# Language-model tower on one core: GpSimd's additions ordered behind the next batch's angles and waves, which move one tile ahead

## The diff under test

VectorE starts the angles of the next batch ahead of tile 0, reduces them at tile 0, bounds them at tile 1 and makes the waves at tile 4; ScalarE takes the sines at tile 3 and TensorE turns the waves at tile 5. GpSimd issues the eight gathers of a batch together and then makes the eight additions: the first waits for the next batch's angles, the fourth for its waves. The value bias is spread and multiplied ahead of batch 0's angles and waves. One of the twelve leads (number 7) comes into the loop, and those behind it move up by one.

```diff
@@ constants
-           (8, 2): ((4, 2, 4),), (8, 3): ((5, 0, 2),), (8, 4): ((5, 2, 4),), (8, 5): ((6, 0, 2),), (8, 6): ((6, 2, 4),)}
+           (8, 2): ((4, 2, 4),), (8, 3): ((5, 0, 2),), (8, 4): ((5, 2, 4),), (8, 5): ((6, 0, 2),),
+           (8, 6): ((6, 2, 4),), (8, 7): ((7, 0, 4),)}
+ADDED_BEFORE_WAVES = 3
@@ gpsimd
-                for t in range(NT):
-                    if b + 2 < NB:
+                if b + 2 < NB:
+                    for t in range(NT):
                         gather(b + 2, t)
-                    if b > 0:
+                if b > 0:
+                    for t in range(NT):
+                        if b + 1 < NB and t == 0:
+                            pool.wait_ge(angles_done, b + 2)
+                        if b + 1 < NB and t == ADDED_BEFORE_WAVES:
+                            pool.wait_ge(waves_done, b + 2)
                         add_output_bias(b - 1, t)
@@ vector
             split_bias()
+            spread_v_b()
             start_angles(0)
             reduce_angles(0)
             bound_angles(0)
             make_waves(0)
-            spread_v_b()
             finish_output_bias()
             for b in range(NB):
+                if b + 1 < NB:
+                    start_angles(b + 1)
                 for t in range(NT):
                     take_hidden(b, t)
...
                     if t == 1 and b > 0:
                         invert_deviation(b - 1)
                     if b + 1 < NB:
+                        if t == 0:
+                            reduce_angles(b + 1)
                         if t == 1:
-                            start_angles(b + 1)
-                        if t == 2:
-                            reduce_angles(b + 1)
-                        if t == 3:
                             bound_angles(b + 1)
-                        if t == 5:
+                        if t == 4:
                             make_waves(b + 1)
@@ scalar
-                        if t == 4:
+                        if t == 3:
                             take_sines(b + 1)
...
-                if n == MAXIMA_TURNED_BEFORE:
+                if n == MAXIMA_TURNED_BEFORE + 1:
                     take_row_shift()
                 take_lead(n)
@@ tensor
+            turn_v_b()
             turn_waves(0)
-            turn_v_b()
...
-                    if t == 6 and b + 1 < NB:
+                    if t == 5 and b + 1 < NB:
                         turn_waves(b + 1)
...
                 row_scores(k)
-                lead(k, 0, DC)
+                if k + 1 < N_GROUPS:
+                    lead(k + 1, 0, DC)
```

## The program it belongs to

```python
# embedding, per token: theta, then sin and cos, then one projection
theta = 2.0 * jnp.pi * freq * t[None, :, None] + phase      # 64 frequencies a token
sin_c = amp * jnp.sin(theta)
cos_c = amp * jnp.cos(theta)
wave_repr = jnp.concatenate([sin_c, cos_c], axis=-1)
embedded = jnp.einsum('btf,df->btd', wave_repr, W_proj) + b_proj
h = embedded + token_bias[token_ids]                        # 512 wide
# attention on _layernorm(h); it ends in  ... @ o_w.T + o_b, added to h
# then the experts on the second layer norm, added to h
```

## Baseline

| what | value |
|---|---|
| time, median of 3 runs | 3479.42 us (3475.38 to 3488.59) |
| the profiled execution: its time, its span | 3491.25 us, 3489.5 us |
| TensorE matmul busy, whole span | 3194.3 us (92%) |
| VectorE, ScalarE, GpSimd busy, whole span | 2106.6 us (60%), 1214.2 us (35%), 1670.0 us (48%) |
| start of line 418 (waves) of three successive batches | 73.31, 100.61, 127.95 us |
| TensorE matmul busy in 120 to 150 us, granted clock | 19.84 of 30 us, 0.83 |
| DMA in 120 to 150 us and in 150 to 180 us | 75% busy at 268 GB/s, 96% at 372 GB/s |

### One profiled run, no edit

The page is one execution under the profiler, slowest core; times in us unless marked ns, Lnnn a source line. Parts: engine busy times, 40 slices in busy tenths (PEclk is TensorE's granted clock), DMA queues, the critical chain, the costliest instruction groups (busy, mean ns, idle before and its releaser), DMA issues. The chain is left out here.

```text
span 3489.5 us, 61645 instructions
## 1 busy us (share of the span) xinstructions
PE 3194.3 (92%) x20358; PEld 1656.6 (47%) x20366; DVE 2106.6 (60%) x5862; ACT 1214.2 (35%) x2823; POOL 1670.0 (48%) x924
## 2 busy tenths in 40 slices
PE   4678999999999999999999999999999998787997
PEld 2344434444444444444444444444444443365775
DVE  6864444566656665666466646664666467674554
ACT  3763333333324333333333333333333333321111
POOL 5741544355545554555455545553555356553332
PEclk9899999999999999999999999999999999888999
DMA  5865100121211010100110010001010100206996
GB/s 174 307 242 173 49 31 28 34 77 58 73 51 57 16 32 31 41 20 26 39 37 16 23 49 31 20 17 56 16 37 14 58 16 13 79 7 199 259 255 146
DMA packets 123825, 253.64 MB, mean 73 GB/s; under 512 B 38844, under 2 KB 41532, under 8 KB 121072
## 3 DMA queue, kind: packets, MB, share of 16 engines
q1 hardware_dynamic: 79456, 200.37, 17.1%
q0 software_dynamic: 44048, 49.26, 5.5%
HBM read 144.61 MB, written 202.16 MB: 99 GB/s over the span
## 5 line engine op out<-in xcount | busy, mean ns | idle before, releaser
L1170 POOL TENSOR_TENSOR a_first_probs<-a_first_probs,a_probs 128x2048 f32<-128x2048 f32 (+2 forms) x256 | 951.0, 3715 | 802.4 <-ACT a_probs L1250 784.4
L1410 DVE CUSTOM_DVE_ANT_0 a_spread<-a_ps_ring,a_work 128x128 bf16<-128x128 f32 (+1 forms) x1488 | 753.8, 554 | 763.7 <-PE a_ps_ring L1746 759.7
L1250 ACT ACTIVATE a_probs<-a_ps_ring 128x512 f32<-128x512 f32 (+3 forms) x1280 | 507.6, 474 | 367.8 <-PE a_ps_ring L1778 261.8
L1181 POOL DMA_INDIRECT d_slots<-a_rows,a_place_i x349 | 347.8, 997 | 79.6 <-issue 71.8
L1177 POOL TENSOR_TENSOR a_attn_t<-a_attn_t,a_sum_inv 128x512 f32<-128x512 f32 x64 | 81.9, 1280 | 501.2 <-DVE a_sum_inv L1425 501.2
L1768 PE MATMUL a_ps_ring<-a_k_t,a_q_t 32*128 32x512 f32 (+3 forms) x1536 | 219.4, 536 | 52.0 <-DVE a_row_max L1410 37.7
L1768 PE MATMUL a_ps_ring<-a_heads 32*128 32x512 f32 (+3 forms) x1536 | 213.2, 532 | 36.6 <-DVE a_row_max L1410 25.9
L1250 ACT ACTIVATE a_first_probs<-a_ps_ring 128x512 f32<-128x512 f32 x256 | 135.8, 606 | 302.7 <-PE a_ps_ring L1778 277.6
L1730 PEld LDWEIGHTS a_ps_dense<-a_v_w,a_work 128*128 128x128 f32 x1920 | 218.9, 192 | 33.2 <-issue 33.2
L1425 DVE RECIPROCAL a_sum_inv<-a_sum_inv 128x128 f32<-128x128 f32 x256 | 229.6, 928 | 4.3 <-ACT a_sum_inv L1269 4.3
L1734 PE MATMUL a_ps_dense<-a_work,a_k_w 128*128 128x512 f32 x480 | 222.0, 605 | 9.1 <-ACT a_spread L1285 9.1
(11 more groups left out here) (323 smaller groups left out, 5048.9 us busy)
## 6 DMA issues: line engine op xcount, KB each, us to landing
d_normed_t<-e_normed_t SPq DMA_DIRECT2D x7, 2048.0 KB, 12.7
a_work<-d_normed_t SPq DMA_DIRECT2D x7, 2048.0 KB, 7.9
a_hidden<-d_hidden SPq DMA_DIRECT2D x56, 256.0 KB, 2.7
out<-a_hidden SPq DMA_DIRECT2D x56, 256.0 KB, 2.0
d_slots<-a_rows SPq DMA_DIRECT2D x32, 408.8 KB, 5.3
x_rows<-d_slots SPq DMA_DIRECT2D x32, 408.8 KB, 5.6
d_hidden<-e_hidden SPq DMA_DIRECT2D x5, 2048.0 KB
x_w_gate<-w_gate SPq DMA_DIRECT2D x16, 512.0 KB, 6.3
```

The lines of the kernel that those rows point to most:

```text
L1170: nc.gpsimd.tensor_tensor(total_of, total_of, probs_of(m)[:, :, 0:width], ALU.add).then_inc(added, 1)
L1181: nc.gpsimd.indirect_dma_start(slot_rows, bass.IndirectOffsetOnAxis(ap=place_i[:, j, choice:choice + 1], axis=0), rows[:, j, :], None, bou ...
L1250: nc.scalar.activation(probs_of(m)[:, h, 0:width], score_bank(m, h)[:, 0:width], ACT.Exp).then_inc(exp_done, 1)
L1410: nc.vector.tensor_tensor_reduce(unused[:, (HG * k + h) % N_UNUSED, 0:width], row_bank(k, h)[:, 0:width], decay[:, at:at + width], 1.0, NE ...
```

## On the chip

The edit saved 0.54% of the run time.

| | before | after |
|---|---|---|
| time, median of 7 runs each | 3483.58 us (3475.38 to 3488.59) | 3464.73 us (3455.69 to 3466.31) |
| ratio, 95% interval | | 0.9946 [0.9929, 0.9964] |
| the profiled execution: its time, its span | 3491.25, 3489.5 us | 3466.19, 3464.4 us |
| TensorE matmul busy, whole span | 3194.3 us | 3191.1 us |
| VectorE busy, whole span | 2106.6 us | 2079.6 us |

The kernel became 18.85 us faster by the medians. The interval lies clear of 1, and it contains the bound of half a per cent. Only VectorE's busy time changed much: 27.0 us less for the same 5862 instructions.

What follows compares the result with a forecast made beforehand. TensorE bounds the whole program, but a loop through VectorE's angles, ScalarE's sines, the waves and next tiles paces the embedding. 24 - 6 + 4 + 3 = 25 us, unchanged by later stages, gives 3454 us, range 3438 to 3469.

Steps and rivals of the forecast that it cites:

- The stretch: Embedding, VectorE's angles: GpSimd's additions lengthen lines 397 and 405; with them behind, ScalarE's 4.03 us wait goes, 24 us in six batches.
- The give-back by the late reciprocal: Embedding batches: the deviation's reciprocal stands behind the angles' start and reduction, so ScalarE scales later, some 1 us a batch, -6 us.
- The worth of the earlier places: Embedding batches: angles start earlier, which with the additions behind them ends ScalarE's wait for angles; no size of its own.
- slower case: Embedding batches: delayed reciprocal holds ScalarE, bunched gathers and late stores hold DMA, losing more than the additions gave; about 3492 us.
- The start: Start of embedding: VectorE idles 6.68 us until the value bias is multiplied; doing that earlier saves 4 us.
- The first projection that moved into the loop: Embedding loop: the lead moved into it fills idle TensorE, 2 to 4 us, counted as 3 in the sum.

## Looking back

### Why the forecast held in its direction and range, and where its sum was off

The forecast was 3454 us in a range from 3438 to 3469, from a sum of 25 us; measured were 3464.73 us and 18.85 us less than before. The 25 us were taken off 3479.42 us, the median of the first three runs; that of all seven is 3483.58. The main cause of the gain is that GpSimd's bias additions no longer run beside VectorE's angle and wave operations. Moved behind them, with the eight gathers of a batch issued ahead of them and the rest of the kernel as before, they made the seven batches that follow the first 20.7 us shorter (185.19 to 164.48 us); narrowed to 16 of 512 columns in the old order, which leaves the output bias out of the other 496, with gathers and additions alternating, 20.6 us shorter (164.57 us). What part of this comes by way of TensorE's clock was not separated: over one batch in the middle of the stage it was granted 0.81 before and 0.86 with the additions moved, and its busy time went from 17.70 to 16.59 us.

**The stretch: right in kind, 3.3 us too large.** The forecast read the loss from VectorE's turns (0.43 us alone, 1.68 beside an addition) and its three reductions (2.11 and 3.74), and took ScalarE's wait of 4.03 us for the angles as what would go, 24 us in six batches. The additions moved alone gave 20.7 us, and ScalarE's wait for the angles fell to 1.15 us. Not every VectorE operation is stretched beside an addition: the timeline of the kernel before shows the statistics at their usual 0.68 us:

```profile
117.80 1.28 POOL L334 TENSOR_TENSOR a_heads<-a_heads,e_b_out 128x512 f32<-128x512 f32 x1
117.92 0.68 DVE L431 BATCH_NORM_STATS2 e_stats<-e_hidden 128x6 f32<-128x512 f32 x1
```

The Trainium skill, page "SBUF — State Buffer", section "Who interferes with whom", says that VectorE and GpSimd share a pair of SBUF ports as an exclusive lock, that a VectorE operation with two SBUF inputs or in a two-port mode has to take its turn with a GpSimd operation that reads SBUF, and that one with a single SBUF input outside those modes does not. By that rule the reductions (two SBUF inputs) wait, the turns (a tensor-scalar operation, which that section counts among those that can enter a two-port mode) can have to wait, and the statistics do not; the trace agrees with 3.74, 1.68 and 0.68 us.

**The give-back by the late reciprocal: right mechanism, size far too small.** This is the step that failed. The forecast held that the reciprocal of the deviation, now behind the start and the reduction of the angles, would cost some 1 us a batch, 6 us in all. ScalarE's wait for it went from 0.20 to 3.43 us. With only the reciprocal taken one tile earlier, ahead of the reductions though still behind the start of the angles, the same batches took 157.04 us instead of 173.47: standing behind the reductions cost 16.4 us, 0.3 to 4.6 us a batch.

**The worth of the earlier places: not in the sum.** The forecast took the earlier start of the angles only as a help against the wait for the angles. With the angles, the waves and their turning on TensorE one or two tiles earlier, ScalarE's wait for the turned waves went too: in the middle of the stage it was 2.79 us a batch before and 2.92 us with the additions moved alone, and in the change as made none in the same batches. The 157.04 us are 7.4 us below the additions moved alone; that difference holds everything else in which these two kernels differ, and the earlier places were not tried by themselves with the additions moved and the reciprocal where it was. In the change as made, the net of the two, with the wait for rows below, took back 9.0 us of the 20.7.

**DMA: named only as a risk.** The forecast had the gathers bunched and DMA loaded in its slower case, and counted nothing in the sum. In one batch it came true: VectorE waited 3.58 us for gathered rows that shared the DMA engines with 3 MB of weights. With the weights loaded 1 MB a batch the wait was gone and the batches took 3.9 us less.

**The start: 4 us forecast, 6.4 us measured, and only in part by the step that was named.** The value bias ahead of batch 0's waves took only 2.4 us from the moments of batch 0 when it was the only change. The whole change gained 6.4 us from the first angles to those moments (37.82 to 31.40 us), with VectorE making the angles of batch 1 while it waits for the first tile.

**The first projection that moved into the loop at the end of the stage (a "lead"): 2 to 4 us forecast, 0.65 us measured** from the last moments to the beginning of the attention (61.58 to 60.93 us). Over all kernels that were run this stretch took 59.82 to 60.97 us with the lead in its new place and 59.39 to 61.58 us with it in the old one, so the 0.65 us cannot be told from nothing.

Together the stage gave 19.56 us by the traces instead of 25: 20.7 - 9.0 + 6.4 between and ahead of the batches, 0.65 behind them, and 0.77 because the first rows arrived earlier. That the forecast came as near as it did is in part luck: the reciprocal cost 16.4 us where 6 were counted, and the worth of the earlier places, which was not counted, made up for most of that. The later stages neither added nor took back anything that can be told from the scatter of the runs.

### What to carry to other kernels

Where GpSimd and VectorE run side by side, compare the duration of one and the same VectorE operation in a stretch with and without GpSimd's operation; if it grows, and its result is awaited, give GpSimd's work a place behind it. When a step moves ahead in an engine's queue, look at what it overtakes: a reciprocal of 0.18 us that stood behind three reductions and one tile's addition and statistics, some 3.2 us of other work, cost 16.4 us over the stage. Without that delay the batches took only 7.4 us less than with nothing but GpSimd's work moved, so the cost was more than the earlier places are seen to be worth. A faster stage also asks for its rows earlier, so loads that fit beside the gathers at the old pace can be late at the new one.

### What the runs showed of the hardware that was not expected

The eight gathers of batch 5 took a median of 14.6 us from issue to landing in the kernel after, up to 18.5 us: they were issued within 10 us, beside 3 MB of weight loads, while the DMA engines were full from 123 to 150 us. With one weight load of 1 MB beside them the median was 13.4 us and the longest 14.2 us. In the kernel before, gathers into the same buffer had the 3 MB beside them too, but were issued over 23 us between additions; they took a median of 8.8 us, up to 9.6 us.

In five batches of the kernel after, a gather that GpSimd issued while VectorE ran its three reductions took 1.43 to 1.44 us instead of 0.95 us on GpSimd. The reductions themselves stayed at 2.12 to 2.13 us. With the reciprocal ahead of the reductions, gathers issued wholly beside the same reductions took 0.94 to 0.95 us in four batches and 1.36 us in the fifth, so the reductions alone do not explain it; the cause stays open.
